# A fused transformer block: values and text-key scores of two batches in one narrow tile instead of two full ones

## Chip, cores and metric

The kernel runs on all 8 cores of one Trainium2 chip. Each core computes 2 of the 16 batches, all by the same program, without any exchange. The metric is the time of the slowest core in microseconds of device time.

## What is computed

Per batch, a state-space convolution kernel makes 128 token rows of width 1024 and 32 text rows are appended: 160 positions. Then a layer norm, causal attention with 32 query heads on 8 key and value heads of 32 columns, its output projection added to the input, a second layer norm and a feed-forward layer with binary weights and routed scales. The part that the change touches:

```
h = concatenate([h, txt], axis=1)                       # 128 tokens, then 32 texts
xq, xk = apply_rotary_emb(xq), apply_rotary_emb(xk)     # x @ Wq, x @ Wk by heads
xk, xv = repeat(xk, 4, axis=2), repeat(xv, 4, axis=2)
scores = einsum('bqhd,bkhd->bhqk', xq, xk) / sqrt(32)
scores = where(tril(ones((s, s))), scores, -inf)
out = einsum('bhqk,bkhd->bqhd', softmax(scores), xv) @ Wo
```

## The kernel before

The kernel is written by hand, engine by engine: one block of code per engine (`block.sync`, `block.tensor`, `block.scalar`, `block.gpsimd`, `block.vector`), each executed in the order in which it is written, with semaphores between them. On all of them the order is the order of the calls; nothing reorders them. A core has T = 320 columns, 160 for each batch: `AB[b]` are the 128 tokens of batch b, `BB[b]` its 32 texts, and `LAST[b]` its last 128 positions, that is 96 tokens and 32 texts.

PSUM has eight banks. Four of them (`pj`) go to projections, transposes and attention outputs, in the order that `USES` (line 48) lists for each bank; `bank`, `full`, `read` and `free` turn a name of that list into the waits and increments. The other four (`sa`) go round over the attention's score tiles in the order of `SCORES`: M0 to M7 are tiles for the maxima of the 8 key heads (three each: tokens of either batch, then texts), S0 to S5 the six groups of scores that are exponentiated (four tiles each, one per key head). A score tile can only be written when the tile four places before it has been read.

Attention runs in these steps.

- Query, key and value products in f16 with weights and activations split in a high and a low part, three matmuls for each of 8 blocks of the contraction. `v_product(t)` (line 560) makes values: t = 0 and 1 for the tokens of the two batches, t = 2 and 3 for `LAST` of the two. Two of them share a bank, of 256 columns each; ScalarE's `v_copy` brings a bank to `vv`.
- `maxima_scores(kv)` on TensorE, `maxima(kv)` on VectorE: scores with queries on the partitions, reduced to a maximum for each query. After each two key heads, `maxima_by_head(j)` transposes the maxima on TensorE, VectorE's `maxima_split(j)` splits them into two f16 parts, and a DMA writes them as two more rows of the queries, so that the later scores come out with the maximum subtracted.
- `scores(n)` on TensorE: scores with keys on the partitions. Groups 0, 1, 3 and 5 are tokens of one batch for four key heads; groups 2 and 4 (`part == 2`) are the texts of both batches: 256 columns of scores of all 128 tokens (line 633), then in columns 256 to 511 the scores of `LAST` keys, over a mask (lines 636 and 639). The mask leaves only the last 32 of those 128 rows, so that no token counts twice.
- `probabilities(n)` on ScalarE: the exponential of each score tile, into `pf`.
- `values(n)` on TensorE: products of `pf` with the values (line 649; line 661 for texts) and with ones, for the sums (line 653; line 664 for texts). All are f32, with an output of 32 rows per key head in one of four strips of rows: 0 to 31, 32 to 63 and so on. Each f32 matmul stands in the trace as two records.
- `inverses(n)` on ScalarE, `normalised(n)` on VectorE, `attention_hi` and `attention_lo`, and then the output projection.

Between these, VectorE and GpSimd make the high and low parts of the output projection's weights (`low_o`, line 1492 on VectorE).

On TensorE the calls around the change are, in order: `maxima_scores(3)`, `total`, `v_product(2)`, `maxima_by_head(1)`, `v_product(3)`, `maxima_scores(4)`, `scores(0)`, `maxima_scores(5)`, `scores(1)`, `maxima_by_head(2)`, `values(0)`, `maxima_scores(6)`, `scores(2)`, `maxima_scores(7)`, `values(1)`, `maxima_by_head(3)`, `values(2)`, `scores(3)`, `scores(4)`, `values(3)`, `scores(5)`, `values(4)`. On VectorE: `maxima(3)`, `queries_of_texts(3)`, `maxima_split(1)`, `low_o(0)`, `maxima(4)`, `low_o(1)`, `low_o(2)`, `maxima(5)`, `maxima_split(2)`, `low_o(3)`, `maxima(6)`, `normalised(0)`, `maxima(7)`. On ScalarE: `high_o(0)` to `high_o(2)`, `v_copy(2)`, `probabilities(0)`, `probabilities(1)`.

Of the kernel before, what the change touches and what calls it, by code (L numbers as in the profile page):

```python
# [14 lines left out]
P = 128  # L15
# [23 lines left out]
LAST = [slice(TB * b + 32, TB * b + TB) for b in range(CH)]  # L39
# [10 lines left out]
    ("mean0 qk4a qk1a qk3a gram3 O0 O2 first", 1), ("mean1 qk4b qk1b qk3b v23 R0 maxT3 O4", 0),  # L50
# [13 lines left out]
def fusion_kernel(nc, D, out_d):  # L64
    with ExitStack() as ctx, ExitStack() as early, ExitStack() as late:
# [68 lines left out]
        vv = sb("vv", [P, 4, NKV, HD])  # L134
# [234 lines left out]
        def _(pe):  # L369
# [190 lines left out]
            def v_product(t):  # L560
                if t == 0:
                    pe.wait_ge(lo_v, 1)
                if t % 2 == 0:
                    v_product.bank = bank(f"v{t}{t + 1}")
                ps, f = v_product.bank
                cols = (AB + LAST)[t]
                o = ps[:, 256 * (t % 2):256 * (t % 2) + 256]
                for k in range(KB):
                    mm(o, x1[:, 0, k, cols], wv[:, 0, k, :], start=(k == 0), stop=False)
                    mm(o, x1[:, 0, k, cols], wv[:, 1, k, :], start=False, stop=False)  # L570
                    last = mm(o, x1[:, 1, k, cols], wv[:, 0, k, :], start=False, stop=(k == KB - 1))
                if t % 2 == 1:
                    last.then_inc(f, 1)
# [42 lines left out]
            def scores(n):  # L616

                kh, part = GROUPS_OF_HEADS[n]
                for g in range(4):
# [15 lines left out]
                    s_ = s[:, 256:512].rearrange("p (b h q) -> p b h q", b=2, h=4)  # L635
                    mm(s_, identb, maskK[:, P:].rearrange("p (b q) -> p b q", b=2).unsqueeze(2).broadcast_to([P, 2, 4, 32]),
                       start=True, stop=False, skip_group_check=True)
                    for b in range(2):
                        last = mm(s_[:, b], ks[0:98, kv, LAST[b]], qs[0:98, hs, BB[b]], start=False, stop=(b == 1), skip_group_check=True)
                    last.then_inc(f, 1)  # L640

            def values(n):
# [13 lines left out]
                for c in range(2):  # L656
                    for b in range(2):
                        for g in range(4):
                            if c == b == 0:
                                score_read(pe, f"S{n}{g}")  # L660
                            mm(o[32 * g:32 * g + 32, 128 * b:128 * b + 128], vv[:, 2 * c + b, 4 * kh + g, :],
                               pf[:, 4 * (n % 2) + g, 256 * c + 128 * b:256 * c + 128 * b + 128], start=(c == b == 0), stop=(c == 1), skip_group_check=True)
                    for g in range(4):
                        last = mm(o[32 * g:32 * g + 32, 256:512], ones[:, :], pf[:, 4 * (n % 2) + g, 256 * c:256 * c + 256],
# [21 lines left out]
            v_product(3)  # L686
# [148 lines left out]
        def _(act):  # L835
# [139 lines left out]

            def v_copy(t):
# [42 lines left out]
            v_copy(2)  # L1019
# [718 lines left out]
```

## Time and profile before

| What | us |
|---|---|
| median of 3 runs | 253.16 |
| lowest, highest | 252.68, 270.66 |
| profiled execution, as timed | 254.04 |
| its span on the slowest core (core 2) | 252.1 |
| span of the fastest core | 247.7 |
| TensorE busy on core 2 | 190.9 (76%) |
| VectorE busy | 188.5 (75%) |
| ScalarE busy | 114.8 (46%) |
| GpSimd busy | 94.3 (37%) |

In the rows PE is TensorE's matmuls, PEld its weight loads, DVE VectorE, ACT ScalarE, POOL GpSimd and SP SyncE. A row of a timeline has the start, the duration, the line of the kernel, output and inputs with their shapes, and in brackets how long the engine had been idle before and what it waited for. "128*32 128x512" is a matmul with 128 rows and 32 columns of weights and 512 moving columns. Matmuls overlap: the distance from one start to the next says what one costs, not its duration. A clock of 1.00 is 2.4 GHz, 0.50 is 1.2 GHz.

### The profile page before, as it was taken

The page shows a single profiled execution, that of the slowest core. Times are in us where ns is not written, and L with a number is a line of the kernel's source. Part 1 is how long each engine was busy: PE and PEld are TensorE (multiplying, and loading weights), DVE is VectorE, ACT ScalarE, POOL GpSimd, SP SyncE. Part 2 cuts the span into 40 slices and gives each one's busy share as a digit, 9 for nine tenths or more (in the row PEclk, how much of TensorE's full clock was granted, in tenths as well). Part 3 has the DMA queues.
Part 4 walks back from the last instruction along what each step waited for, and adds up shares of the span by engine and source line. Part 5 has one row for each costly group of instructions (what it writes and reads, how often), then busy time and mean ns, then how long its engine had stood idle before and what let it go on. Part 6 is the DMA issues. An engine that isn't in the chain of part 4 may idle for free.

```text
span 252.1 us, 5480 instructions; the slowest of 8 cores (247.7 to 252.1 us)
## 1 busy us (share of the span) xinstructions
PE 190.9 (76%) x2310; PEld 139.6 (55%) x2310; DVE 188.5 (75%) x303; ACT 114.8 (46%) x149; POOL 94.3 (37%) x99
## 2 busy tenths in 40 slices
PE   0096783469382529999999898887997998897795
PEld 0031761437271216777789763534377977875694
DVE  3969999978988999663153898975338778887974
ACT  2268936247845387001102268848647650241500
POOL 0488576243303000585513299282043402120100
PEclk9999599657978557999999999996799999999999
DMA  6979930000000000098696100007950000000022
GB/s 125 282 186 286 322 120 0 3 0 3 4 5 0 0 0 3 1 264 194 171 272 120 43 3 0 4 1 245 289 169 0 3 3 0 4 7 19 29 82 78
DMA packets 13374, 21.04 MB, mean 83 GB/s; under 512 B 3595, under 2 KB 12430, under 8 KB 12558
## 3 DMA queue, kind: packets, MB, share of 16 engines
q1 hardware_dynamic: 13350, 20.70, 29.6%
q8 instruction: 18, 0.29, 0.5%
q14 instruction: 6, 0.05, 0.0%
HBM read 16.88 MB, written 1.31 MB: 72 GB/s over the span
## 4 chain that ended last, share of the span: by engine, by line
DVE 44%; PE 35%; issue 9%; DMA 5%; ACT 3%; POOL 2%; SPq 1%; DVEq 0%; POOLq 0%
DVE gt L1291 4%; PE psum L541 4%; PE psum L542 4%; PE psum L543 4%; DMA qs<-rt 3%; DVE prod L1381 3%; DVE mxa L1451 2%; DVE g L1290 2%; PE psum L785 2%; PE psum L784 2%; DVE wo L1492 2%; PE psum L729 2%; PE psum L731 2%; PE psum L730 2%; DVE lw L1275 2%
## 5 line engine op out<-in xcount | busy, mean ns | idle before, releaser
L541 PE MATMUL psum<-x,wqk 128*128 128x320 f16 x80 | 24.7, 309 | 7.5 <-DVE x L1413 7.5
L542 PE MATMUL psum<-x,wqk 128*128 128x320 f16 x80 | 24.8, 310 | 0.0
L543 PE MATMUL psum<-x,wqk 128*128 128x320 f16 x80 | 24.7, 309 | 0.0
L729 PE MATMUL psum<-x,wo 128*128 128x160 f16 x104 | 21.8, 233 | 1.5 <-DVE h L1596 1.5
L731 PE MATMUL psum<-x,wo 128*128 128x160 f16 x104 | 21.8, 233 | 0.0
L730 PE MATMUL psum<-x,wo 128*128 128x160 f16 x104 | 21.8, 233 | 0.0
L1131 POOL TENSOR_TENSOR wo<-lw,wo 128x1024 f32<-128x1024 f32 x5 | 15.3, 3061 | 13.1 <-ACT lw L872 13.1
L1151 POOL TENSOR_TENSOR att<-prod 128x320 f32<-128x320 f32 x5 | 8.4, 1677 | 31.4 <-DVE prod L1440 31.4
L784 PE MATMUL psum<-x,wqk 128*128 128x160 f16 x128 | 18.4, 233 | 0.0
L785 PE MATMUL psum<-x,wqk 128*128 128x160 f16 x128 | 18.4, 233 | 0.0
L974 ACT ACTIVATE rt<-att 128x640 f16<-128x640 f32 x5 | 3.7, 737 | 31.5 <-POOL att L1152 27.0
L429 PE MATMUL psum<-wo,g 128*32 128x64 f32 x256 | 10.5, 258 | 8.8 <-DVE sq L1309 5.7
L996 ACT ACTIVATE rawkv<-psum,fac 128x512 f32<-128x512 f32 x24 | 14.9, 691 | 1.3 <-PE psum L630 0.7
L1451 DVE TENSOR_REDUCE mxa<-psum 128x4 f32<-128x512 f32 x16 | 10.3, 683 | 6.4 <-PE psum L594 6.1
L1161 POOL TENSOR_SCALAR raw<-raw,scale 128x1024 f32<-128x1024 f32 x4 | 11.6, 2906 | 7.8 <-DVE dq L1319 7.8
L541 PEld LDWEIGHTS psum<-x,wqk 128*128 128x128 f16 x80 | 8.1, 101 | 11.2 <-issue 7.8
L429 PEld LDWEIGHTS psum<-wo,g 128*32 128x32 f32 x256 | 7.6, 133 | 11.1 <-issue 10.9
L784 PEld LDWEIGHTS psum<-x,wqk 128*128 128x128 f16 x128 | 12.5, 98 | 0.6 <-issue 0.5
L785 PEld LDWEIGHTS psum<-x,wqk 128*128 128x128 f16 x128 | 12.5, 98 | 0.0
L1473 DVE TENSOR_TENSOR att<-psum,att 128x512 f32<-128x512 f32 (+1 forms) x6 | 3.6, 600 | 11.0 <-ACT att L1006 10.4
L1291 DVE TENSOR_TENSOR gt<-x,xfT 128x1024 f32<-128x1024 f32 x4 | 11.3, 2834 | 0.0
L429 PE MATMUL psum<-wo,gt 128*32 128x64 f32 x256 | 10.3, 257 | 1.3 <-issue 1.3
(268 smaller groups left out, 613.5 us busy)
## 6 DMA issues: line engine op xcount, KB each, us to landing
raw<-in_wq SPq DMA_DIRECT2D x1, 4096.0 KB, 18.6
raw<-in_wo SPq DMA_DIRECT2D x4, 1024.0 KB, 7.9
raw<-in_wf SPq DMA_DIRECT2D x1, 4096.0 KB, 15.8
qs<-rt SPq DMA_DIRECT2D x24, 80.0 KB, 4.9
out<-h SPq DMA_DIRECT2D x8, 160.0 KB, 1.9
rawkv<-in_wk SPq DMA_DIRECT2D x1, 1024.0 KB, 10.6
rawkv<-in_wv SPq DMA_DIRECT2D x1, 1024.0 KB, 12.8
grid<-in_grid SPq DMA_DIRECT2D x1, 840.0 KB
```

Source lines behind the costliest of these rows:

```text
L429: last = mm(by_steps[q % 2][r:r + 32, h // 4, :], part[:, gr % 2, LH * (q % 2) + h, :, :].rearrange("p i c -> p (i c)"), ampL[:, LH * q + ...
L541: mm(out, w_hi(k), x[:, 0, k, :], start=(k == 0), stop=False)
L542: mm(out, w_hi(k), x[:, 1, k, :], start=False, stop=False)
L543: last = mm(out, w_lo(k), x[:, 0, k, :], start=False, stop=(k == KB - 1))
L729: mm(ps[:, 0:TB], wo[:, 0, k, c], x[:, 0, k, :], start=(k == 0), stop=False)
L730: mm(ps[:, 0:TB], wo[:, 0, k, c], x[:, 1, k, :], start=False, stop=False)
L731: last = mm(ps[:, 0:TB], wo[:, 1, k, c], x[:, 0, k, :], start=False, stop=(k == KB - 1))
L784: mm(ps[:, 0:TB], wf[:, k, c], x2[:, 0, k, CB[b]], start=(k == 0), stop=False)
L785: last = mm(ps[:, 0:TB], wf[:, k, c], x2[:, 1, k, CB[b]], start=False, stop=(k == KB - 1))
L1131: gp.tensor_tensor(amp, lw[q % 4], amp, ALU.mult).then_inc(low_ready, 1)
L1291: v.tensor_tensor(gt[:, s], s_i, x_i, ALU.mult).then_inc(g_ready, 1)
L1451: v.tensor_reduce(mxa[:, b, kv, :], ps.rearrange("p (h k) -> p h k", h=4), AX.X, ALU.max).then_inc(score_free(f"M{kv}{b}"), 1)
```

## The change

The values of the texts alone replace the two tiles of `LAST`. One tile holds the 32 texts of batch 0 in rows 0 to 31 and those of batch 1 in rows 32 to 63; the two batches' matmuls alternate, with 32 columns of weights each. There is no fourth product. The scores of text queries on text keys go to 64 rows in the same way: batch b's keys in strip b, and the mask (64 columns of weights) blanks the rows of the other batch. The products with values read 64 rows for this part instead of 128, of one tile of values instead of two. ScalarE copies 64 rows of 256 columns instead of 128 rows of 512.

```diff
-LAST = [slice(TB * b + 32, TB * b + TB) for b in range(CH)]
...
-    ("mean0 qk4a qk1a qk3a gram3 O0 O2 first", 1), ("mean1 qk4b qk1b qk3b v23 R0 maxT3 O4", 0),
+    ("mean0 qk4a qk1a qk3a gram3 O0 O2 first", 1), ("mean1 qk4b qk1b qk3b v2 R0 maxT3 O4", 0),
...
-        vv = sb("vv", [P, 4, NKV, HD])
+        vv = sb("vv", [P, 3, NKV, HD])
...
             def v_product(t):
                 if t == 0:
                     pe.wait_ge(lo_v, 1)
+                if t == 2:
+                    ps, f = bank("v2")
+                    for k in range(KB):
+                        for a, w in ((0, 0), (0, 1), (1, 0)):
+                            for b in range(CH):
+                                last = mm(ps[32 * b:32 * b + 32, 0:256], x1[:, a, k, BB[b]], wv[:, w, k, :], start=(k == a == w == 0), stop=(k == KB - 1 and a == 1))
+                    last.then_inc(f, 1)
+                    return
                 if t % 2 == 0:
                     v_product.bank = bank(f"v{t}{t + 1}")
                 ps, f = v_product.bank
-                cols = (AB + LAST)[t]
+                cols = AB[t]
...
-                    s_ = s[:, 256:512].rearrange("p (b h q) -> p b h q", b=2, h=4)
-                    mm(s_, identb, maskK[:, P:].rearrange("p (b q) -> p b q", b=2).unsqueeze(2).broadcast_to([P, 2, 4, 32]),
+                    s_ = s[0:64, 256:512].rearrange("p (b h q) -> p b h q", b=2, h=4)
+                    mm(s_, identb[:, 0:64], maskK[:, P:].rearrange("p (b q) -> p b q", b=2).unsqueeze(2).broadcast_to([P, 2, 4, 32]),
                        start=True, stop=False, skip_group_check=True)
                     for b in range(2):
-                        last = mm(s_[:, b], ks[0:98, kv, LAST[b]], qs[0:98, hs, BB[b]], start=False, stop=(b == 1), skip_group_check=True)
+                        last = mm(s_[32 * b:32 * b + 32, b], ks[0:98, kv, BB[b]], qs[0:98, hs, BB[b]], start=False, stop=(b == 1), skip_group_check=True)
...
                 for c in range(2):
+                    rows = slice(0, (P, 64)[c])
                     for b in range(2):
                         for g in range(4):
...
-                            mm(o[32 * g:32 * g + 32, 128 * b:128 * b + 128], vv[:, 2 * c + b, 4 * kh + g, :],
-                               pf[:, 4 * (n % 2) + g, 256 * c + 128 * b:256 * c + 128 * b + 128], start=(c == b == 0), stop=(c == 1), skip_group_check=True)
+                            mm(o[32 * g:32 * g + 32, 128 * b:128 * b + 128], vv[rows, 2 if c else b, 4 * kh + g, :],
+                               pf[rows, 4 * (n % 2) + g, 256 * c + 128 * b:256 * c + 128 * b + 128], start=(c == b == 0), stop=(c == 1), skip_group_check=True)
                     for g in range(4):
-                        last = mm(o[32 * g:32 * g + 32, 256:512], ones[:, :], pf[:, 4 * (n % 2) + g, 256 * c:256 * c + 256],
+                        last = mm(o[32 * g:32 * g + 32, 256:512], ones[rows, :], pf[rows, 4 * (n % 2) + g, 256 * c:256 * c + 256],
...
             v_product(2)
             maxima_by_head(1)
-            v_product(3)
             maxima_scores(4)
...
+            def v_copy_texts():
+                ps = full(act, "v2")
+                A(vv[0:64, 2, :, :].rearrange("p k d -> p (k d)"), ps[0:64, 0:256], ACT.Copy, scale=1.0 / XS).then_inc(v_ready, 1)
+                act.wait_ge(v_ready, 2)
+                nc.scalar.sem_inc(free("v2"), 1)
...
-            v_copy(2)
+            v_copy_texts()
...
-    key = r - 96
-    query = np.arange(64) % 32
...
-    masks[:, 288:352] = np.where((key[:, None] >= 0) & (key[:, None] <= query[None]), np.float32(0), never)
+    query = np.arange(64)
+    masks[:, 288:352] = np.where((r[:, None] // 32 == query[None] // 32) & (r[:, None] % 32 <= query[None] % 32), np.float32(0), never)
```

On TensorE, this stood around the transposes of the maxima of key heads 2 and 3 (`mxa`, `mxb`; the first row of each group carries its waits, `sa_free` being the semaphores of the score banks):

```order
L570 MATMUL psum<-wv,x 128x256
L571 MATMUL psum<-wv,x 128x256
L611 MATMUL psum<-ident,mxa 8x128 [waits sa_free2,sa_free3,sa_free1,pj_free3]
L611 MATMUL psum<-ident,mxa 8x128
L613 MATMUL psum<-ident,mxb 2x4x32 x2
L569 MATMUL psum<-wv,x 128x256
L570 MATMUL psum<-wv,x 128x256
```

This stands there now, from the total of squares before the values to the first scores of key head 4:

```order
L461 MATMUL psum<-sq,avg 128x1 [waits diag_ready]
L567 MATMUL psum<-wv,x 32x256 [waits pj_free1]
L567 MATMUL psum<-wv,x 32x256 x47
L618 MATMUL psum<-ident,mxa 8x128 [waits sa_free2,sa_free3,sa_free1,pj_free3]
L618 MATMUL psum<-ident,mxa 8x128
L620 MATMUL psum<-ident,mxb 2x4x32 x2
L599 MATMUL psum<-bmask 128x512 [waits sa_free0,qb_ready,stacked3]
```

The 24 value products behind the transposes are gone, the scores of key head 4 follow directly, and 48 products of 32 rows stand ahead instead of 24 of 128.

In the second text group (`scores(4)`), the first key head and the start of the next were on TensorE:

```order
L633 MATMUL psum<-qs,ks 128x128 [waits sa_free0,text_rows2]
L633 MATMUL psum<-qs,ks 128x128
L636 MATMUL psum<-bmask 128x256
L639 MATMUL psum<-qs,ks 128x128 x2
L633 MATMUL psum<-qs,ks 128x128 [waits sa_free1]
```

and are now, with the same waits:

```order
L640 MATMUL psum<-qs,ks 128x128 [waits sa_free0,text_rows2]
L640 MATMUL psum<-qs,ks 128x128
L643 MATMUL psum<-bmask 64x256
L646 MATMUL psum<-qs,ks 32x128 x2
L640 MATMUL psum<-qs,ks 128x128 [waits sa_free1]
```

Nothing moves here; the mask's output has 64 rows, and the two products behind it 32 each.

## Rows read from the trace of the kernel before

**Rows 1.** Cores: span and mean granted clock

```profile
core 2: 252.1 us, clock 0.905
...
core 5: 251.3 us, clock 0.919
```

**Rows 2.** VectorE's timeline: start us, us, instruction [idle before, releaser]

```profile
146.34 0.41 DVE L1460 TENSOR_SCALAR mt<-psum 8x256 f16<-8x256 f32 x1
...
148.13 1.28 DVE L1492 SCALAR_TENSOR_TENSOR wo<-raw,scale,wo 128x1024 f16<-128x1024 f32 x1 [0.16 <-DVE mt L1461]
149.40 1.29 DVE L1451 TENSOR_REDUCE mxa<-psum 128x4 f32<-128x512 f32 x2
...
151.01 3.33 DVE L1492 SCALAR_TENSOR_TENSOR wo<-raw,scale,wo 128x1024 f16<-128x1024 f32 x2
...
157.12 0.41 DVE L1460 TENSOR_SCALAR mt<-psum 8x256 f16<-8x256 f32 x1 [1.18 <-PE psum L613]
...
164.06 1.29 DVE L1451 TENSOR_REDUCE mxa<-psum 128x4 f32<-128x512 f32 x2
```

**Rows 3.** TensorE's timeline, value products of texts and what follows

```profile
142.47 0.27 PE L569 MATMUL psum<-wv,x 128*128 128x256 f16 x1
...
144.98 0.27 PE L571 MATMUL psum<-wv,x 128*128 128x256 f16 x1
145.71 0.38 PE L611 MATMUL psum<-ident,mxa 128*8 128x128 f32 x2 [0.45 <-DVE mxb L1453]
...
148.76 0.38 PE L592 MATMUL psum<-bmask 128*128 128x512 bf16 x1
...
150.28 0.38 PE L629 MATMUL psum<-bmask 128*128 128x512 bf16 x1
...
162.51 0.39 PE L594 MATMUL psum<-ks,qs 96*128 96x128 f16 x4
```

**Rows 4.** Chain that ended last, in order of time: start us, us, what

```profile
172.65 0.37 PE psum L633 x2
...
187.26 0.61 ACT att L1004
```

**Rows 5.** TensorE's timeline around narrow tiles: transposes, products with values

```profile
135.33 0.38 PE L613 MATMUL psum<-ident,mxb 128*2 128x128 f32 x2
135.55 0.38 PE L592 MATMUL psum<-bmask 128*128 128x512 bf16 x1
...
156.70 0.38 PE L613 MATMUL psum<-ident,mxb 128*2 128x128 f32 x2
157.01 1.07 PE L649 MATMUL psum<-rawkv,vv 128*32 128x512 f32 x8
157.89 1.04 PE L653 MATMUL psum<-rawkv,ones 128*32 128x512 f32 x8
158.87 0.39 PE L592 MATMUL psum<-bmask 128*128 128x512 bf16 x1
```

**Rows 6.** ScalarE's timeline: a copy of 512 columns, a pass over 256

```profile
150.97 0.58 ACT L978 ACTIVATE vv<-psum 128x512 f32<-128x512 f32 x1
...
168.43 0.38 ACT L1004 ACTIVATE att<-psum 128x256 f32<-128x256 f32 x1 [1.73 <-PE psum L664]
```

**Rows 7.** TensorE's timeline, scores of text keys in the second text group

```profile
174.31 0.42 PE L639 MATMUL psum<-qs,ks 98*128 98x128 f16 x2
174.53 0.42 PE L633 MATMUL psum<-qs,ks 98*128 98x128 f16 x2
```

**Rows 8.** Stretches on core 2: length, busy PE, PEld, DVE, ACT, POOL; clock, DMA share, GB/s

```profile
170.00:172.00 2.00, 1.04 (x4) 0.31 (x4) 1.65 (x3) 0.70 (x2) 0.00 (x0) 1.00 0.01 1
172.00:174.00 2.00, 1.35 (x12) 1.25 (x13) 1.83 (x3) 2.00 (x4) 1.15 (x1) 0.56 0.73 262
178.00:180.00 2.00, 2.00 (x13) 0.53 (x6) 0.00 (x0) 0.95 (x2) 0.00 (x0) 0.73 0.91 270
```

**Rows 9.** The page's slices, each 6.3 us: granted clock in tenths

```profile
PEclk9999599657978557999999999996799999999999
```

## Prediction

> **What bounds the kernel now.** I read the cores first, then the chain that ended last, then the timelines of VectorE and TensorE over the attention (us 137 to 190), then the granted clock. Core 2 is the slowest of eight, 252.1 us, and core 5 the next, 251.3 [rows 1]; core 2's timelines are used below, and the other cores run the same order.
>
> The change lies in two stages with different limits. In the first (us 138 to 172) the chain runs on VectorE. Its rows follow each other without a gap: after the maxima of key head 3 and a copy of text queries come the split of the maxima (146.34), a weight remainder (148.13), the maxima of key head 4 (149.40), two more remainders (151.01) [rows 2]. It waits for TensorE 1.18 us before the next split at 157.12, but that is TensorE answering to VectorE's own maxima just before. TensorE has time to spare here: its transposes at 145.71 had waited 0.45 us for VectorE [rows 3]. In the second stage (172.65 to 187.26) the chain runs through TensorE without a break, from the first scores of the second text group to the last products with values, after which ScalarE starts on the sums [rows 4]. A microsecond taken from TensorE is worth nothing in the first stage and its full size in the second.
>
> **The change, part by part.** The sum is made against the profiled execution: span 252.1 us, 254.04 us as timed, so 1.94 us lie around the span. That execution is 0.88 us over the median of 253.16; the change is added to the median at the end.
>
> *Values of the texts.* Before, two products of 24 matmuls each stand on either side of the transposes of the maxima; 24 of them go from 142.47 to the last start at 144.98, or 2.51 / 23 = 0.109 us each [rows 3]. Now one tile holds 48 matmuls of 32 output rows, two by two in the strips of rows 0 to 31 and 32 to 63. No f16 product in strips stands in the trace; the nearest rows are the f32 products with values in four strips: eight records of 512 columns from 157.01 to 157.89, 0.11 us per record [rows 5], where the rate of the value products (256 columns in 0.109 us) makes 0.218 us. So strips run at least two at a time. If they do so here, 48 matmuls cost 24 x 0.109 = 2.6 us and TensorE saves 2.6 us; if not, 5.2 us and it saves nothing. I take 2.6, as the strip rows are nearest. The tile then ends near 145.1, as the first of the two did; the transposes still wait for VectorE until 145.71, and the scores of key head 4 start near 146.15 instead of 148.8. VectorE comes to them at 149.40, after the remainder that stands ahead of them in its own order. So the 2.6 us is worth 0 on the path, and turns into a gap on TensorE: scores for key head 4 and one score tile of group 0 took 1.52 us (148.76 to 150.28), and the next tile needs a bank that VectorE frees halfway through its two maxima, at about 150.05. So it is idle from about 147.7 to 150.2, where before it was busy.
>
> *ScalarE's copy of the values.* 0.58 us for 512 columns becomes about 0.38, as a pass over 256 columns shows [rows 6]. The 0.2 us brings the first exponentials forward, which the following maxima of key head 5 don't need (VectorE has the two remainders at 151.01 ahead of them) and the next ones can't use, since three of their four banks wait for VectorE. Worth 0; nothing else is queued behind it that sets the end. No DMA, no instruction of VectorE, GpSimd or SyncE moves.
>
> *Scores of text keys.* Per key head the two 128-column products go into different strips. Before, the pair takes 174.53 - 174.31 = 0.22 us at 1.2 GHz [rows 7], so 0.11 at 2.4 GHz; overlapped it would take half. The gain for four key heads is 4 x 0.055 = 0.21 us, or 0.43 at 1.2 GHz. The mask keeps its 256 columns. Against it: each key head now goes from 128 columns of weights to 64, to two strips of 32, and back. What such a change costs has rows at both ends. A transposition with 8 weight columns is followed by a full-width matmul after 0.22 us (135.33 to 135.55), as much as between any two such, so a narrow tile that stands alone costs about 0. Into four strips it is 0.31 (156.70 to 157.01), and out of them 0.98 (157.89 to 158.87) against 0.88 for the same work before (157.01 to 157.89): about 0.1 us at either end [rows 5].
>
> In the first text group (us 160 to 162.5) this is hidden: the maxima of key head 7, queued behind on TensorE, start at 162.51 and VectorE takes them at 164.06, so up to about 1 us is free [rows 2, 3]. In the second group (172.65 on) it is on the path: four entries and three exits (the fourth exit leads into strips that are there now) at 0.1 us make 0.7, less 0.21: +0.5 us at 2.4 GHz. That stretch runs at 1.2 GHz [rows 8], where pieces double, but the clock comes back by 179, and what is pushed behind that runs at full rate; so I keep +0.5. Lower end: no cost of changing, -0.2. Upper end: eleven changes of width (three per key head, the last one there now) at twice 0.1, less 0.43: +1.8.
>
> The Trainium skill, "TensorEngine Tiling (Array Packing)", section "Key Properties", says that changing the tiling mode drains the engine, while changing the tile within a mode does not. The trace agrees for the strips and shows nothing for the lone narrow tile. By the rule without exception the sum would go by the upper end.
>
> *Products of values for the texts.* The second half reads 64 key rows instead of 128; columns and matmul count stay, so its time does. One change of shape in the middle, in the second stage: 0.1 us, from 0 to 0.2. In the first stage it is covered.
>
> Sum: 0 + 0 + 0.5 + 0.1 = **+0.6 us**: 254.04 + 0.6 = 254.6 for an execution like the profiled one, and 253.16 + 0.6 = **253.8 us** from the median. About 2% (5.1 us) is what a measurement of this kernel can tell from no change.
>
> **Rivals.**
>
> *The clock falls in the new gap.* At us 172 the granted clock falls to 0.50, 1.2 GHz, after TensorE had been busy only 1.04 us of the two before, and it is back by 179 [rows 8]. The new gap of 2.5 us is of the same kind. Against it: scores follow the gap, and the two remainders at 151.01 give VectorE 3 us of work before it needs them. A fall at 151 that ends by 154.5 therefore costs nothing. One of 6 us, as here, doubles the 1.18 us in which VectorE waits before 157.12 [rows 2]: +1.2, 253.16 + 0.6 + 1.2 = 255.0. One that lasts as the slices from 44 to 63 us show, 10 us or more [rows 9], also doubles the first products with values (157.01 to 158.87, 1.9), the maxima scores behind them (about 1.1) and the first text tiles (0.4 of it uncovered): 1.2 + 1.9 + 1.1 + 0.4 = +4.6, **258.4 us**, slower than before. It decides if 1.2 GHz still holds at 158. Core 2 shows no fall in the slices from 101 to 170 us, which speaks for the short ones.
>
> The Trainium skill, "TensorE: Matmul & The Clock Gate", section "HAM oscillation — how this bites in real kernels", holds that waits between bursts of matmuls bring the lower clock back, burst after burst. By that rule this would be the likeliest case; the fall at 172 agrees, and by it the time would be the 255.0 of a single fall.
>
> *Strips don't overlap.* Then the tile ends at 142.47 + 5.2 = 147.7 and the transposes start 2.0 us later than 145.71. VectorE's split, and with it everything up to 172, comes 2.0 us later: 255.8 with the rest. For it: no row has f16 strips. Against: rows 5.
>
> *Every change of width drains.* +1.8 and +0.2: 255.2. For it: the 0.1 at the strips. Against: 0 at the transposes.
>
> *Less on the path.* The narrow tiles cost nothing, the pair gains 0.2 to 0.4, and the fall at 172 comes shorter, as luck has it; it can gain only as far as the next core, 0.8 us under core 2 [rows 1]. About 252.6.
>
> **How the numbers follow.** Forecast 0.45 (own range 253.2 to 254.6); short fall of the clock 0.16 (255.0); long fall 0.07 (258.4); strips in turn 0.07 (255.8); drains 0.10 (255.2); less on the path 0.15 (252.6). 8 in 10 lie from 252.2 (the lowest run, 252.68, less the gain of the pair) to 256.6: it takes in both ends of the unknown costs and all but the long fall. Faster by over 2% needs 5 us of TensorE that the path does not hold: 0.02. Slower by over 2% is the long fall, most of it, and a remnant of sums: 0.06. Within 2%: 0.92.
>
> **What would show it.** Right: the text tile takes about 2.6 us; transposes of the second pair of heads within 0.2 us of VectorE's maximum; TensorE idle some 2.5 us before the second score tile of group 0; VectorE's rows from 138 to 172 at the same distances as before; the stretch of the second text scores 0 to 1 us longer. Wrong: VectorE waiting for the split after key head 3 (strips in turn); the clock at 0.50 at 151 to 158; or VectorE's chain shortened between 145 and 172, which would mean that I have misread what it waits for.

## The result, and the profile after

The changed kernel takes 257.14 us (median of 4 runs, 256.70 to 257.62) beside 253.39 us for the kernel before: 1.0155 times, 95% interval 1.0114 to 1.0196. A second comparison (e9 below) gave 1.0175 (1.0139 to 1.0212). So it is slower by 1.5 to 1.8%, and 257.1 us lies outside the predicted range of 252.2 to 256.6.

The metric hides how the loss is spread. Each run gives the span of all eight cores; ratios and means here leave out the runs in the slower state. The mean span over the compared runs is 3.0 us longer than before (252.34 to 249.33 us in the second comparison, interval ±0.6); the slowest core of a run loses 3.9 to 4.4 us by the two ratios, since the cores now differ more. In the profiled execution, 257.62 us as timed, these are the slowest, core 2, and three others; before, the slowest was at 252.1 [rows 1]:

```profile
core 2: 255.6 us, clock 0.878
core 3: 250.5 us, clock 0.905
core 4: 249.9 us, clock 0.911
core 7: 253.3 us, clock 0.879
```

Three things are new in the trace. First, what was forecast for the value tile is there, and so is the gap. TensorE's timeline of core 2, answering to [rows 3]:

```profile
141.89 2.80 PE L567 MATMUL psum<-wv,x 128*32 128x256 f16 x48
145.05 0.38 PE L618 MATMUL psum<-ident,mxa 128*8 128x128 f32 x2 [0.37 <-DVE mxb L1466]
...
149.42 0.39 PE L636 MATMUL psum<-bmask 128*128 128x512 bf16 x1 [2.26 <-DVE mxa L1464]
```

The 48 matmuls take 2.80 us, two at a time. The transposes wait for VectorE as before, and behind the first score tile of group 0 TensorE is idle 2.26 us. ScalarE's copy takes 0.36 us, against 0.58 [rows 6].

Second, VectorE's chain is not at its old distances. Its timeline on the same core, answering to [rows 2]:

```profile
148.68 1.28 DVE L1464 TENSOR_REDUCE mxa<-psum 128x4 f32<-128x512 f32 x2
...
150.28 2.47 DVE L1505 SCALAR_TENSOR_TENSOR wo<-raw,scale,wo 128x1024 f16<-128x1024 f32 x2
...
157.52 3.14 DVE L1505 SCALAR_TENSOR_TENSOR wo<-raw,scale,wo 128x1024 f16<-128x1024 f32 x1 [0.16 <-DVE mt L1474]
160.58 1.27 DVE L1464 TENSOR_REDUCE mxa<-psum 128x4 f32<-128x512 f32 x2
...
169.90 0.41 DVE L1473 TENSOR_SCALAR mt<-psum 8x256 f16<-8x256 f32 x1 [3.33 <-PE psum L620]
```

The two remainders in a row got shorter (2.47 us, 3.33 before), the one after the next split longer: 3.14 us here, 2.2 to 3.1 on the eight cores, against 1.36 before. The reason stands on GpSimd. Its timeline on core 2, of the kernel before and then of the changed one (four scalings of the weights, then two remainders of its own):

```profile
143.42 11.57 POOL L1161 TENSOR_SCALAR raw<-raw,scale 128x1024 f32<-128x1024 f32 x4 [7.78 <-DVE dq L1319]
154.97 4.22 POOL L1165 TENSOR_TENSOR wo<-raw,wo 128x1024 f16<-128x1024 f32 x2
```

```profile
142.77 12.61 POOL L1174 TENSOR_SCALAR raw<-raw,scale 128x1024 f32<-128x1024 f32 x4 [6.92 <-DVE dq L1332]
155.35 4.23 POOL L1178 TENSOR_TENSOR wo<-raw,wo 128x1024 f16<-128x1024 f32 x2
```

VectorE's third remainder and GpSimd's fourth scaling start within 0.1 us of each other, and one of the two is held up. Before, on all eight cores, the remainder starts 0.09 us after the scaling and takes 2.14 us instead of 1.28, and the scaling takes 2.88. Now key head 4's scores are ready early, its maxima start 1.20 us after the remainder ahead of them instead of 1.27, and the third remainder starts only 0.01 to 0.02 us after the scaling. That turns the order round (e1_twice below, where these scores are late again, has the old order): the remainder takes 1.28 us and the scaling 3.92, so GpSimd's four scalings take 12.6 us instead of 11.6. GpSimd's whole tail is 1.0 us later, and VectorE's fourth remainder has to wait for it. On all eight cores the maxima of key head 6 end 16.57 us after the second split, before 15.53. The Trainium skill, "SBUF — State Buffer", section "Who interferes with whom", has both halves of this: a VectorE instruction with two SBUF inputs contends with a GpSimd instruction that reads SBUF, and the order of issue decides who blocks. The trace agrees, with the 1.0 us, for VectorE's third and fourth remainders; it does not for every overlap, as the first remainder (147.48 on core 2) lies inside GpSimd's second and third scalings and takes its usual 1.28 us.

Third, the text scores. TensorE's timeline, a key head from token scores to token scores in the first text group, and one in the second, answering to [rows 5] and [rows 7]:

```profile
162.00 0.27 PE L640 MATMUL psum<-qs,ks 98*128 98x128 f16 x2
162.21 0.30 PE L643 MATMUL psum<-bmask 128*64 128x256 bf16 x1
162.43 0.29 PE L646 MATMUL psum<-qs,ks 98*32 98x128 f16 x2
162.65 0.39 PE L640 MATMUL psum<-qs,ks 98*128 98x128 f16 x2
...
176.71 0.39 PE L640 MATMUL psum<-qs,ks 98*128 98x128 f16 x2
177.04 0.42 PE L643 MATMUL psum<-bmask 128*64 128x256 bf16 x1
177.39 0.29 PE L646 MATMUL psum<-qs,ks 98*32 98x128 f16 x2
177.61 0.39 PE L640 MATMUL psum<-qs,ks 98*128 98x128 f16 x2
```

A key head takes 0.60 us at 2.4 GHz (0.65 in the first group above, where the clock falls at 162.39) and 0.90 at 1.2 GHz; before, 0.33 and 0.64. And the clock falls more often and for longer. Stretches of core 2, answering to [rows 8] (the clock is the third number from the end):

```profile
160.00:162.00 2.00, 0.68 (x5) 0.34 (x6) 2.00 (x4) 0.03 (x1) 0.00 (x0) 1.00 0.01 1
162.00:164.00 2.00, 2.00 (x12) 0.85 (x13) 1.93 (x4) 1.71 (x3) 0.00 (x0) 0.60 0.00 0
...
166.00:168.00 2.00, 2.00 (x12) 0.40 (x8) 0.57 (x2) 0.00 (x0) 2.00 (x2) 0.50 0.00 0
...
178.00:180.00 2.00, 2.00 (x12) 0.56 (x15) 0.00 (x0) 1.52 (x3) 0.00 (x0) 0.50 0.83 262
```

Taken in steps of 1 us over 147 to 185, core by core, every fall to 1.2 GHz lasts either 3.4 us or 6.8 us, in all kernels here. I call them short and long. Before, the profiled execution has seven, all after 169, one of them long. The changed kernel has 17 (seven at 148 to 154, in the new gap; two at 162; eight after 173), two of them long. On core 2 VectorE waits 3.33 us at 169.90 for a TensorE that ran the end of the first text scores, the maxima scores and the products with values at 1.2 GHz.

So the loss lies at different places on different cores. From the second split to the last normalisation the eight cores of the profiled execution take 45.72 us in the mean, before 43.34. Of these +2.38 us, 1.04 arise up to the maxima of key head 6, on every core alike; 0.55 from there to the fourth split, all of it on the two cores with a fall at 162; 0.53 to the fourth normalisation and 0.27 behind it. On core 2, the slowest, the same four are +1.04, +2.99, −0.30 and +0.48: it lost nearly everything ahead of the second text group.

### The profile page after: what moved, and what is told of

The parts are those of the page before. It is cut to its first block, busy times and chain, and to the rows that moved or that the text cites. A ratio compares the mean times of both kernels' runs of the same rounds, so it can differ in the third digit from the quotient of the medians.

```text
span 255.6 us, 5480 instructions; the slowest of 8 cores (249.9 to 255.6 us)
## 1 busy us (share of the span) xinstructions
PE 194.7 (76%) x2310; PEld 138.3 (54%) x2310; DVE 188.8 (74%) x303; ACT 114.7 (45%) x149; POOL 95.4 (37%) x99
## 4 chain that ended last, share of the span: by engine, by line
PE 45%; DVE 34%; issue 8%; ACT 7%; POOL 3%; DMA 1%; DVEq 0%; POOLq 0%; ACTq 0%
PE psum L540 5%; PE psum L541 5%; PE psum L542 4%; DVE gt L1304 4%; DVE prod L1394 3%; DVE g L1303 2%; POOL raw L1174 2%; PE psum L791 2%; ACT rawkv L1009 2%; PE psum L792 2%; PE psum L736 2%; PE psum L738 2%; PE psum L737 2%; DVE lw L1288 2%; PE psum L656 2%
## 5 line engine op out<-in xcount | busy, mean ns | idle before, releaser
L428 PE MATMUL psum<-wo,g 128*32 128x64 f32 x256 | 11.4, 272 | 8.5 <-DVE sq L1322 5.2
L1174 POOL TENSOR_SCALAR raw<-raw,scale 128x1024 f32<-128x1024 f32 x4 | 12.6, 3165 | 6.9 <-DVE dq L1332 6.9
L428 PEld LDWEIGHTS psum<-wo,g 128*32 128x32 f32 x256 | 8.2, 141 | 11.2 <-issue 11.0
L428 PE MATMUL psum<-wo,gt 128*32 128x64 f32 x256 | 11.2, 270 | 1.1 <-issue 1.1
L1182 POOL TENSOR_TENSOR x<-att,x 128x512 f16<-128x512 f32 (+1 forms) x4 | 4.1, 1035 | 19.7 <-ACT x L1023 19.7
## 6 DMA issues: line engine op xcount, KB each, us to landing
rawkv<-in_wv SPq DMA_DIRECT2D x1, 1024.0 KB, 12.6
```

Of the source, the lines that this page charges most:

```text
L428: last = mm(by_steps[q % 2][r:r + 32, h // 4, :], part[:, gr % 2, LH * (q % 2) + h, :, :].rearrange("p i c -> p (i c)"), ampL[:, LH * q + ...
L1174: gp.tensor_scalar(raw[:, k, :], raw[:, k, :], scale[:, 3:4], None, ALU.mult).then_inc(scaled_o, 1)
```

## The experiments

Theory A: the flipped order on VectorE and GpSimd (1.0 us). C: the falls in the gap. D: the drains at each change of width. E, formed after the first four: the narrow tiles cost mostly through the clock, by making its falls long. "Mean" below is the mean span of all cores over the compared runs, less that of the kernel before on the same chip, with a 95% interval from the means of single runs. Ratios are of times, to the kernel before.

**e1_twice**, TensorE's order of before, with narrow tiles:

```
-            v_product(2)
+            v_product(2, done=False)      # no semaphore
             maxima_by_head(1)
+            v_product(2)
```

> The changed kernel with the narrow value product done twice, before and after the second transposes of maxima, so that TensorE's order and its times are those of the kernel before: no gap after the first score tile of group 0. Theory A (the order of GpSimd and VectorE flipped, +1.0 us on every core) and theory C (the clock falls in the gap, about +2 us on the slowest core) both say that their part goes: GpSimd's four scalings back from 12.6 to 11.6 us, from the scale to the maxima of key head 6 17.0 instead of 18.0 us, no 1.2 GHz between 148 and 154, and only the drains are left (theory D): 254.2 to 254.8 us where the kernel before has 253.4. If the loss is all drains, the time stays at 257.

255.67 us, 1.0078 (1.0036 to 1.0120), mean +2.05 ±0.27. GpSimd back at 11.8 us, key head 6's maxima at 15.74, no fall before 169: A and C gone as expected. The loss is not: 2.05 us remain, less than the whole and more than expected of the drains. It is larger than the drains' own length, for the falls after 169 are long on six cores of eight.

**e2_vector_pause**

```
             low_o(1)
+            v.memset(product[:, 256:512], 0.0)
             low_o(2)
```

> The changed kernel with a small VectorE memset (128x256, about 0.3 us, onto an area written later) between the second and the third weight remainder, nothing else changed: the gap on TensorE stays. Theory A: GpSimd's fourth scaling now gets in ahead of the third remainder, the four take 11.6 instead of 12.6 us, the fourth remainder on VectorE takes 1.4 to 2.0 instead of 2.2 to 3.1, the maxima of key head 6 start 0.7 to 1.0 us earlier, and with less idle time there the second fall of the clock (162 to 168) gets rarer: 255 to 256.3 us. Theory C (falls of the clock alone): unchanged, 257 or 0.3 more.

255.41 us, 1.0042 (0.9998 to 1.0085), mean +1.68 ±0.36. One small instruction of 0.27 us undoes the flip: GpSimd 11.53 us, fourth remainder 1.28 to 1.37. Short falls at 148 to 154 on all eight cores, and at key head 6's maxima they cost at most 0.2 us (15.48 to 15.69 after the second split). After 169 six of eight are long again.

**e3_fill**, 19 matmuls of 256 columns into a free bank ahead of the second score tile of group 0:

```
+                    if n in (0,) and g == 1:
+                        o, _ = bank("O1")
+                        for _ in range(19):
+                            mm(o[:, 0:256], x1[:, 0, 0, AB[0]], wv[:, 0, 0, :], start=True, stop=True)
```

> The changed kernel with 19 matmuls of 256 columns into an unused bank in the gap after the first score tile of group 0 (about 2.1 us at 2.4 GHz); the early scores of key head 4 stay. Theory C: no 1.2 GHz at 148 to 154, VectorE's wait before the split of key heads 4 and 5 is 1.2 to 1.4 us on all cores instead of 2.2; if the falls are what costs, 254.5 to 255.5 us. Theory A: the flipped order stays, GpSimd's four scalings still take 12.6 us and the fourth remainder waits for GpSimd's end, so the maxima of key head 6 are no earlier and the time is 256.5 to 257.3.

257.84 us, 1.0141 (1.0078 to 1.0204), mean +2.94 ±0.46. The fall at 148 to 154 is gone on all cores, and the time is not better. That speaks against theory C, but not alone, since other falls come in its place; e15 below, with falls in the gap and no loss, settles it. VectorE's split comes 0.73 us earlier than before (10.04 us after the one ahead of it), only to wait for GpSimd in the fourth remainder (3.14 us on every core). The clock falls at 159 to 163 instead, on eight cores, six times long, and on two of them once more at 174 to 176.

**e4_wide**, 128 columns of weights and 128 rows throughout, narrow value tile kept in rows 0 to 31 and 96 to 127:

```
...
-mm(s_, identb[:, 0:64], ...)                  # s_ = s[0:64, 256:512]
-mm(s_[32 * b:32 * b + 32, b], ks[0:98, kv, BB[b]], ...)
+mm(s_, identb, ...)                           # s_ = s[:, 256:512]
+mm(s_[:, b], ks[0:98, kv, 128 + 64 * b:256 + 64 * b], ...)
...
-rows = slice(0, (P, 64)[c])
+rows = slice(0, P)
```

> The changed kernel with the narrow value tile, its texts in rows 0 to 31 and 96 to 127, and text queries' scores of text keys on 128 rows as before the change (128 columns of weights throughout): no change of width in the text scores and none in the products with values. Theory D (every change of width drains): 0.33 instead of 0.65 us per key head at 2.4 GHz, from the fourth split of maxima to the fourth normalisation 0.8 to 1.0 us less, and 256.0 to 256.4 us. The rival (a narrow tile that stands alone costs nothing): 257. The order of GpSimd and VectorE and the clock are as in the changed kernel by either.

254.57 us, 1.0016 (0.9973 to 1.0060), mean +0.56 ±0.37. More than expected: 2.4 of the 3.0 us go with the narrow tiles, flip and gap still there (GpSimd 12.6 us, maxima of key head 6 at 16.57). Seven falls after 159, all short; three of them are at 162 to 163, and these three cores have none later.

**e5_gpsimd_pause**, in the kernel before, ahead of GpSimd's fourth scaling:

```
+                if k == 7:
+                    gp.memset(rot[:, 1, 0, :], 0.0)
                 scaled(k)
```

> The kernel before with a small GpSimd memset (128x320) ahead of its fourth scaling, nothing else changed. Theory A (the order of GpSimd and VectorE is worth 1.0 us): VectorE's third remainder now gets in first (the pair 2.5 instead of 3.3 us), GpSimd's four scalings take 12.6 to 13.0 instead of 11.6 us, the fourth remainder 2.2 to 3.1 instead of 1.4, and the maxima of key head 6 end 0.9 to 1.3 us later after the second split; 0.5 to 1.3 us over the kernel before, by how the clock's falls lie. The rival: the order is only a mark of something else, and the time stays within 0.3 us.

252.95 us, 0.9999 (0.9976 to 1.0022), mean +0.44 ±0.22. The flip is made (pair 2.47, four scalings 12.78, fourth remainder 3.1, maxima of key head 6 1.2 us later), and yet less than half arrives at the end: all eight cores fall at 161 to 162 instead of after 169, seven of them short, and then run the second text group at 2.4 GHz.

**e6_before_fill**, in the kernel before:

```
+FILL = {(3, 2): ('O4', 5), (4, 0): ('O4', 14)}   # (group, tile): bank, matmuls
+                    if (n, g) in FILL:
+                        name, count = FILL[n, g]
+                        o, _ = bank(name)
+                        for _ in range(count):
+                            mm(o[:, 0:256], wv[:, 0, 1, 0:128], wv[:, 0, 0, :], start=True, stop=True)
```

> The kernel before with 5 and 14 matmuls into an unused bank where TensorE waits for the rows of the text maxima (0.67 us) and for the first probabilities of the second text scores (1.60 us), so that it is not idle at 166 to 170. Theory E (the clock's fall at 169 to 179 is part of both kernels' second stage): no 1.2 GHz between 168 and 180, from the fourth split to the fourth normalisation 13.8 to 14.0 us on every core instead of 14.7 to 16.1, and 0.7 to 1.2 us faster than the kernel before. The rival: the fall comes from something else, time within 0.3 us of before.

254.86 us, 1.0037 (1.0002 to 1.0072), mean +0.55 ±0.34: not faster, a miss. Four cores have no fall, four a short one, but TensorE now waits 1.6 to 2.0 us on all eight cores for the rows of the maxima where it had waited 0.7. The fills brought something else along. The DMA queues of core 0 between 166 and 171 us, where the kernel before has q1 alone:

```profile
q1 hardware_dynamic: 98, 0.47, 32.9%
q8 instruction: 1, 0.02, 1.7%
```

On all eight cores such a packet of 16 KB of instructions starts 2.8 to 3.1 us after the fourth split and takes 0.9 to 1.4 us, and the last part of the rows lands at 4.9 to 5.3 us, before at 3.4 to 3.5. No run moves the packet by itself; in the traces it and the late rows come together (all cores of e6 and e7; without a packet there, the rows land by 4.3 in every run).

**e7_pause_fill**, both edits of e2 and e6 in the changed kernel:

> The changed kernel with VectorE's pause of e2_vector_pause and the matmuls of e6_before_fill. Theory E (the drains cost mostly through the clock, because each key head of the second text scores takes 0.90 instead of 0.64 us at 1.2 GHz and the low clock then lasts 6.6 instead of 3.4 us): with the clock held, 0.65 us per key head, from the fourth split to the fourth normalisation 14.2 to 15.2 instead of 16.8, and 1.6 to 2.6 us less than e2_vector_pause, 0.7 us below to 0.3 above the kernel before. If the drains cost by their own length alone, the gain is that of e6_before_fill, 0.7 to 1.2 us.

255.25 us, 1.0042 (1.0006 to 1.0079), mean +1.08 ±0.26. One fall after 159, a short one, and 0.6 ±0.4 us per core better than e2: not theory E's 1.6 to 2.6. From the fourth split to the fourth normalisation 15.1 to 15.5 us on seven cores; the late rows of e6 are here again (4.7 to 5.3 us after the split, with the packet on all eight cores), so this run does not decide. Beside e6, which has the same fills and the same late rows, the changed kernel with the pause loses 0.5 ±0.4 us.

**e8_best**: e4_wide, the fills of e3 and e6 (19, 5 and 14 matmuls), and

```
-            low_o(3)
             maxima(6)
...
             normalised(2)
+            low_o(3)
```

> e4_wide with 19 matmuls in the gap after the first score tile of group 0, the 5 and 14 of e6_before_fill, and VectorE's fourth remainder moved behind the third normalisation, where VectorE waits for TensorE. By theories A, C and E together the flipped order then delays nobody, the split of key heads 4 and 5 comes 0.7 us earlier than before (as in e3_fill), the maxima of key head 6 end 2 us earlier, and the clock holds: 2 to 4 us faster than the kernel before, 250 to 252 us. If TensorE becomes the bound at once, 0.5 to 1.5 us faster.

251.94 us, 0.9950 (0.9924 to 0.9976), mean −1.36 ±0.23. No fall between 147 and 185 on any core; the last normalisation comes 40.8 us after the second split on all eight, before at 42.2 to 44.5. That is 2.6 us in the mean, and only half of it reaches the end. The moved remainder is the last reader of a buffer into which SyncE loads the feed-forward weights: the load is issued 8.9 us after the fourth split instead of 3.8, and ScalarE waits for it, 0.4 to 4.8 us on all eight cores, before on none. Core 3 of the kernel before, then of e8:

```profile
189.18 7.01 ACT L1042 ACTIVATE wqk<-raw 128x8192 f16<-128x8192 f32 x1
```

```profile
192.82 7.03 ACT L1061 ACTIVATE wqk<-raw 128x8192 f16<-128x8192 f32 x1 [4.85 <-DMA raw<-in_wf]
```

**e9_after_again** is the changed kernel, given above: mean +3.01 ±0.57, nine falls after 159, three long. One of its falls in the gap is long, too (core 2): key head 6's maxima end 17.09 us after the second split there, on the other seven cores at 16.57.

> The changed kernel itself once more, beside the next ones on one chip, for more runs and more cores: every theory says 1.012 to 1.017 of the kernel before, the mean span of its cores 2.6 to 3.1 us longer.

**e10_pairs**, half as many changes of width:

```
+                    for s_, kv, hs, f in pair:       # two key heads
+                        mm(s_, identb[:, 0:64], ...)  # mask
+                    for s_, kv, hs, f in pair:
+                        ...                           # strips
```

> The changed kernel with the text scores issued by pairs of key heads (tokens, tokens, mask, mask, strips, strips), so that there are half as many changes of width: two key heads with the changes of one. Theory D and E (the drains, and the longer low clock that they bring): half of the drains' part, the mean span of cores 0.8 to 1.3 us shorter than the changed kernel, most falls at 170 to 180 short (3.4 us). The rival (the drains are a small term, the order on VectorE and GpSimd the large one): within 0.4 us of the changed kernel.

256.48 us, 1.0127 (1.0086 to 1.0167), mean +2.99 ±0.49: within 0.4 us of the changed kernel, as the rival had it and not as theories D and E had it. Pairs need two banks at once, so TensorE idles longer in the first text group, and seven cores fall at 159 to 163, six of them long. So the run does not separate half the changes of width from more falls.

**e11_dense**, in the kernel before, more work in the text scores without narrow tiles:

```
+                    for _ in range(2):
+                        mm(s_, identb, maskK[:, P:]..., start=True, stop=False)
                     mm(s_, identb, maskK[:, P:]..., start=True, stop=False)
```

> The kernel before with the mask of each text key head written three times (two more full-width matmuls of 256 columns, no change of width): 0.22 us more per key head at 2.4 GHz, 0.43 at 1.2 GHz, where the drains add 0.32 and 0.26. Theory E (it is the sparser stream during the drains that keeps the low clock on, not the length of the work): the falls at 169 to 177 stay at about 3.4 us on most cores, from the fourth split to the fourth normalisation 15.8 to 16.5 us, less than e1_twice's 16.7, the mean span 1.0 to 1.7 us over the kernel before. The rival (more work in that stage lengthens the fall whatever its kind): 6.6 us falls, 17 us and 2.3 us or more over before.

253.07 us, 1.0002 (0.9977 to 1.0027), mean +0.44 ±0.24. At 1.2 GHz a key head takes 1.06 us (token scores start at 172.09 and 173.15 on core 0), longer than the changed kernel's 0.90, and still all seven falls are short. So it is not more time in this stage that makes falls long. Cheaper than expected, too: 15.6 to 15.7 us from split to normalisation on the seven cores, a little under the expected 15.8 to 16.5, and only 0.4 us per core at the end.

**e12_before_late**, the kernel before with only e8's move of the fourth remainder:

> The kernel before with VectorE's fourth remainder behind the third normalisation, as in e8_best, and nothing else. If e8_best owes its time to that move, the maxima of key head 6 end 14.2 us after the second split instead of 15.5, and the kernel is 0.8 to 1.4 us faster than before; if e8_best owes it to the early scores and the filled gaps, within 0.4 us.

253.66 us, 1.0023 (1.0000 to 1.0045), mean +0.25 ±0.20. The maxima of key head 6 end 14.86 us after the split, 0.67 earlier, and nothing of it reaches the end. The move alone is not e8's gain; it brings the late load of weights with it, for which ScalarE waits 0.2 to 4.3 us on seven cores.

**e13_twice_wide**, e1 with the wide tiles of e4:

> e1_twice (value product done twice, TensorE's order of before) with the text scores and the products with values on 128 rows as in e4_wide: no drain, no gap, no flip. If the drains are what e1_twice lost, its mean core span is within 0.5 us of the kernel before, the falls at 169 to 176 are 3.4 us long, ratio 0.998 to 1.003. If e1_twice lost by its doubled value product or its new place, 1.5 us or more over before, ratio 1.006 or more.

254.77 us, 1.0031 (0.9997 to 1.0064), mean +0.38 ±0.26. It differs from e1 by the narrow tiles alone: 1.7 us per core. Core 0 of e1 and of e13 in the second text group, stretches of 2 us:

```profile
170.00:172.00 2.00, 1.82 (x11) 0.78 (x12) 1.39 (x2) 2.00 (x6) 0.69 (x1) 0.50 0.83 360
172.00:174.00 2.00, 2.00 (x16) 0.83 (x18) 0.00 (x0) 1.94 (x5) 0.67 (x1) 0.50 0.99 426
174.00:176.00 2.00, 2.00 (x12) 0.48 (x8) 0.00 (x0) 0.55 (x1) 0.00 (x0) 0.50 1.39 508
176.00:178.00 2.00, 2.00 (x13) 0.51 (x6) 0.00 (x0) 0.81 (x2) 0.00 (x0) 0.80 0.84 279
```

```profile
172.00:174.00 2.00, 1.82 (x15) 1.65 (x16) 1.39 (x2) 2.00 (x6) 0.69 (x1) 0.53 0.68 295
174.00:176.00 2.00, 2.00 (x16) 0.88 (x17) 0.00 (x0) 2.00 (x5) 0.67 (x1) 0.62 1.14 492
176.00:178.00 2.00, 2.00 (x17) 0.63 (x10) 0.00 (x0) 1.20 (x3) 0.00 (x0) 1.00 1.18 442
```

The same work starts under the same low clock (0.50 and 0.53); with wide tiles the clock is back within the second stretch, with narrow ones in the fourth, after the products with values, too, have run at 1.2 GHz.

**e14_narrow_best**, e8 with the changed kernel's narrow tiles:

> e8_best with the changed kernel's narrow text scores and 64-row products with values. If the drains by themselves are small and it was the clock that made them dear, and the filled gaps hold the clock at 2.4 GHz: 0.65 instead of 0.33 us per key head, from the fourth split to the fourth normalisation 14.8 to 15.2 us instead of 13.8, 1.0 to 1.6 us over e8_best, ratio 0.998 to 1.002. If the drains bring the low clock by themselves, in spite of the filled gaps: 1.2 GHz at 160 to 180 again, 2.4 us or more over e8_best, ratio 1.004 or more.

252.66 us, 0.9926 (0.9887 to 0.9965), mean −1.61 ±0.27. The narrow tiles stay narrow, and the clock holds. Against e8 they cost nothing that a time shows, less than either expectation; but the late load of e8 is here, too (0.2 to 4.3 us of waiting on all eight cores), and can hide a loss ahead of it. TensorE and stretches on core 0:

```profile
168.41 0.27 PE L646 MATMUL psum<-qs,ks 98*128 98x128 f16 x2
168.62 0.30 PE L649 MATMUL psum<-bmask 128*64 128x256 bf16 x1
168.84 0.23 PE L652 MATMUL psum<-qs,ks 98*32 98x128 f16 x2
169.01 0.28 PE L646 MATMUL psum<-qs,ks 98*128 98x128 f16 x2
```

```profile
168.00:170.00 2.00, 2.00 (x18) 1.08 (x16) 1.81 (x3) 2.00 (x5) 0.93 (x1) 1.00 0.00 0
170.00:172.00 2.00, 2.00 (x21) 0.77 (x23) 1.10 (x1) 2.00 (x6) 1.25 (x1) 1.00 0.00 0
```

A key head takes 0.60 us here, so the drains are all there. The last normalisation comes 41.1 to 41.7 us after the second split, 0.5 us (median) after e8's: that is what the drains are worth up to there while the clock stays up. This is the fastest of the versions with the change, 0.7% faster than the kernel before; its interval overlaps e8's.

**e15_wide_pause**, e4 with e2's pause:

> e4_wide with VectorE's pause of e2_vector_pause: no drain, no flip, the gap stays. By the flip's trace (1.0 us at the maxima of key head 6) it should be up to 0.5 us per core faster than e4_wide, at the kernel before, ratio 0.998 to 1.002; if the flip moves the clock's fall to a place where it costs less, as in e5_gpsimd_pause, no faster than e4_wide.

253.45 us, 0.9990 (0.9952 to 1.0027), mean −0.07 ±0.30. The gap stays, with a fall in it on six cores, and the mean is that of the kernel before. Five of these falls are short. The long one (core 5) puts key head 6's maxima at 16.23 us after the second split, beside 15.48 to 15.69 on the others.

## Why the prediction was wrong, step by step

Four of the kernels make a square, in us per core against before:

| | order flipped | order as before (pause) |
|---|---|---|
| narrow text tiles | +3.01 ±0.57 (changed kernel) | +1.68 ±0.36 (e2) |
| wide text tiles | +0.56 ±0.37 (e4) | −0.07 ±0.30 (e15) |

The narrow tiles are worth 1.7 to 2.5 us, the flip 0.6 to 1.3. Whether either makes the other dearer is not shown: the four values differ from a plain sum by 0.7 ±0.8 us. The narrow tiles cost mostly through the clock. In kernels with narrow text tiles 34 of the 60 falls after 159 are long (changed kernel twice, e1, e2, e3, e7, e10), against 3 of 55 in those with wide ones (before, e4, e5, e6, e11, e12, e13, e15); e8 and e14, with all gaps filled, have none. In the changed kernel itself only 5 of 19 are long. The narrow tiles add falls as well: in all these kernels, the 11 cores with wide tiles and a fall at 159 to 163 have none later, and of the 19 such cores with narrow tiles 11 have a second one. Together a core of the changed kernel spends 5.1 us after 159 at 1.2 GHz, one with wide tiles 3.1. The slowest of eight cores then adds another 1 to 2 us, as the cores' falls differ.

- *Values of the texts, "worth 0 on the path and turns into a gap".* The tile (2.80 us, 2.6 forecast), the copy (0.36 us) and the gap (2.26 us of 2.5) came as said, and gap and lost matmuls are worth 0 (e15). But "worth 0 on the path" is the first step that failed. It took VectorE's chain as fixed, since VectorE comes to the scores in its own order, and held that no instruction of VectorE or GpSimd moves. A shift of 0.07 us was enough to turn the order of the two round, and that cost 1.04 us on every core of the profiled execution. "VectorE's chain shortened" stood among the signs of an error; that it would lengthen did not.
- *The clock falls in the new gap.* It did, on seven cores, short, and "a fall that ends by 154.5 costs nothing" held to within 0.2 us at key head 6's maxima (e2, e15). The long one of e9 cost 0.5 us there, not the 1.2 forecast. What this rival lacked is the fall at 162, which is the one that hurts (core 2, the slowest, has it without any in the gap).
- *Scores of text keys, "+0.5".* The second step that failed, as a term and not on every core. Its premise that a lone narrow tile costs about 0, read from the transposes [rows 5], is refuted: about 0.27 us more per key head at either clock, each change about 0.1. The rival "every change of width drains" had the mechanism, and the Trainium skill's rule that changing the tiling mode drains the engine, "TensorEngine Tiling (Array Packing)", section "Key Properties", agrees with the 0.60 against 0.33 us. Its price of 1.8 is about the 1.7 of e1 against e13 by luck: the drains by themselves are worth 0.5 us at a held clock (e14 against e8; e7 against e6), the rest is the clock. What failed is the sentence "the clock comes back by 179, and what is pushed behind that runs at full rate". With narrow text tiles the clock came back later (e1 beside e13) or fell once more. On core 2 of the changed kernel the second group itself is no longer than before (15.78 us from the fourth split to the fourth normalisation, before 16.08, both with a long fall); on the six cores with short falls alone it is 15.5 to 15.7, before 14.7 to 15.5.
- *The first text group, "hidden, up to about 1 us is free".* The third step that failed, and the largest on the slowest core. It is true on cores without a fall at 162: there the way from key head 6's maxima to the fourth split takes 4.66 us, as before. On core 2 it takes 7.65; the chain goes through TensorE from 161.32, through this group, to the split at 169.90.
- *Products with values, +0.1.* From the fourth to the last normalisation 8.3 us instead of 8.16 where the clock holds: about +0.13, as said.

What stays open: whether it is the drains' pauses or the emptier array of a 32- or 64-column tile that keeps the clock low. e11 excludes only that it is the added time. Also open is how e8's and e14's gain splits among the fills, the early scores and the moved remainder; the move alone (e12) and the two later fills alone (e6) gained nothing, each with a new wait for a DMA of its own.

## What to carry to other kernels

Price a narrow matmul tile not by its columns but by the changes of width around it, about 0.1 us each here, and then ask at which clock the stage runs: in a stage where the clock falls, such tiles mostly doubled the length of the fall (six of eight cores in e1) and cost three times their own time (1.7 us beside 0.5). Before calling time on one engine free, look for near ties between VectorE and GpSimd instructions that hold each other up, as 0.07 us decided here which waits. Before moving an instruction, ask which load waits for its buffer. And compare all cores, not the slowest alone: here one mean per run settled in about 12 runs what the slowest core left within its noise.

## What the runs showed of the hardware that was not expected

- Every fall of TensorE's clock between 147 and 185 us, in all profiled executions, lasted 3.4 or 6.8 us. With wide text tiles a fall at 159 to 163 spared the next one on 11 of 11 cores (eight of them in e5), with narrow ones on 8 of 19.
- VectorE's two-input remainder and GpSimd's scaling, starting within 0.1 us of each other, held each other up: 2.14 instead of 1.28 us for the one, or 3.92 instead of 2.88 for the other, and 0.07 us turned it round. A remainder that started well inside a scaling took its 1.28 us.
- More matmuls in the program can delay a small transfer: in e6 a 16 KB packet of instructions came with rows that landed 1.5 to 1.9 us later.
- Longer work in a stage can be nearly free: e11 put 0.43 us per key head into a stage that ran at 1.2 GHz, and the cores ended 0.4 us later in all.
